# A running sum in one scan of 1,032 columns in place of eight of 128, and two ScalarE copies moved ahead in their step

### What is the reference?

```python
q = sigmoid(q); k = sigmoid(k)                                  # [B, H, L, 16]
sink_incoming   = normal / sum_d((q + EPS) * (cumsum(k, L) + EPS))
source_outgoing = normal / sum_d((k + EPS) * (cumsum(q, L) + EPS))
conserved_sink   = sum_d((q + EPS) * (cumsum(k * source_outgoing, L) + EPS)) / normal
conserved_source = sum_d((k + EPS) * (cumsum(q * sink_incoming, L) + EPS)) / normal
sink_allocation = sigmoid(conserved_sink)
cs = exp(conserved_source)
source_competition = cs / cumsum(cs, L) * normal
out = causal_dot_product(q * sink_incoming / normal, k, v * source_competition) * sink_allocation
```

### What does the change do?

Each of the eight segments gets a column of its own ahead of its 128 columns, which holds the carry; `gate`, the factor of the scan, is 0 in these columns and 1 elsewhere, so that one scan over 8 x 129 = 1,032 columns starts anew at each segment. The carry is copied into column 0 of the next source tile. What reads or writes q, k, the weighted ones or the sums skips that column. On ScalarE, the odd q and the copy of q and k are issued ahead of the wait for `cons_done` and of the allocation, and no longer behind them.

```diff
-        qk = sb("qk", [P, 2, 2 * DC, B, P])
+        qk = sb("qk", [P, 2, 2 * DC, B, P + 1])
-        cum = sb("cum", [P, 2 * DC, B, P])
-        carry = sb("carry", [P, 2, 2 * DC, B])
-        wtd = sb("wtd", [P, 2 * DC, B, P])
+        cum = sb("cum", [P, 2 * DC, B, P + 1])
+        gate = sb("gate", [P, 2 * DC, B, P + 1])
+        wtd = sb("wtd", [P, 2 * DC, B, P + 1])
...
                 if middle:
+                    act.wait_ge(S["qk_sig"], v + 1)
+                    if back:
+                        act.wait_ge(S["st_ps"], 2 * u + 2)
+                    nc.scalar.activation(q_odd[:].rearrange("p c b n -> p (c b) n"), qk[:, v % 2, 0:DC].rearrange("p c b n -> p (c b) n")[:, :, 1:],
+                                         ACT.Copy, scale=odd).then_inc(S["q_odd_done"], 1)
+                    if back:
+                        act.wait_ge(S["o_ps"], 2 * u + 2)
+                    nc.scalar.copy(qk_back[:].rearrange("p g b n -> p (g b) n"), qk[:, v % 2].rearrange("p g b n -> p (g b) n")[:, :, 1:]).then_inc(S["qk_copied"], 1)
                     act.wait_ge(S["cons_done"], v + 1)
                     if back:
                         act.wait_ge(S["fac_done"], v)
                     nc.scalar.activation(alloc[:], cons[:, 0], ACT.Sigmoid).then_inc(S["alloc_done"], 1)
-                    act.wait_ge(S["qk_sig"], v + 1)
...
-                    nc.scalar.activation(q_odd[:].rearrange("p c b n -> p (c b n)"), qk[:, v % 2, 0:DC].rearrange("p c b n -> p (c b n)"),
...
-                    nc.scalar.copy(qk_back[:].rearrange("p g b n -> p (g b n)"), qk[:, v % 2].rearrange("p g b n -> p (g b n)")).then_inc(S["qk_copied"], 1)
...
-                for g in range(2 * DC):
-                    for b in range(B):
-                        a = nc.vector.tensor_tensor_scan(cum[:, g, b, :], ones, src[:, g, b, :], carry[:, i, g, b:b + 1], ALU.mult, ALU.add)
-                a.then_inc(S[name], 1)
+                whole = lambda a: a.rearrange("p g b n -> p (g b n)")
+                nc.vector.tensor_tensor_scan(whole(cum[:]), whole(gate[:]), whole(src), zero[:, 0:1], ALU.mult, ALU.add).then_inc(S[name], 1)
                 dve.wait_ge(S[name], t + 1)
-                nc.vector.tensor_copy(carry[:, i], cum[:, :, :, P - 1]).then_inc(S["carry1" if i == 0 else "carry2"], 1)
+                nc.vector.tensor_copy(after[:, :, :, 0], cum[:, :, :, P]).then_inc(S["carry1" if i == 0 else "carry2"], 1)
```

More of the change, by code:

```diff
@@ L227, in flow_block @@
         x1 = sb("x1", [P, B, D])
-        names = """in_const in_raw w_high w_ready reset stats_in mv_in ve_in rstd_in mr_in off_in hn_in hT_ps hT_high
+        names = """ones_set in_const in_raw w_high w_ready reset stats_in mv_in ve_in rstd_in mr_in off_in hn_in hT_ps hT_high
             hT_low qk_ps v_ps qk_sig v_kept cum1 carry1 prod1 sums1 recip1 recip_n1 rT_ps rT_kept
@@ L250, in flow_block @@
         NCONST = 16 * 9
+        NRESET = 8
         def plain(eng):
@@ L539, in step @@
                     for g in range(2 * DC):
-                        a = nc.scalar.activation(qk[:, t % 2, g].rearrange("p b n -> p (b n)"), psum[:, 4 + g // 2, (g % 2) * NP:(g % 2 + 1) * NP],
+                        a = nc.scalar.activation(qk[:, t % 2, g, :, 1:], psum[:, 4 + g // 2, (g % 2) * NP:(g % 2 + 1) * NP].rearrange("p (b n) -> p b n", b=B),
                                                  ACT.Sigmoid, bias=bqk[:, g // DC, g % DC:g % DC + 1], scale=1.0)
@@ L549, in step @@
                     nc.scalar.activation(alloc[:], cons[:, 0], ACT.Sigmoid).then_inc(S["alloc_done"], 1)
-                    act.wait_ge(S["qk_sig"], v + 1)
-                    if back:
-                        act.wait_ge(S["st_ps"], 2 * u + 2)
-                    nc.scalar.activation(q_odd[:].rearrange("p c b n -> p (c b n)"), qk[:, v % 2, 0:DC].rearrange("p c b n -> p (c b n)"),
-                                         ACT.Copy, scale=odd).then_inc(S["q_odd_done"], 1)
-                    if back:
-                        act.wait_ge(S["o_ps"], 2 * u + 2)
-                    nc.scalar.copy(qk_back[:].rearrange("p g b n -> p (g b n)"), qk[:, v % 2].rearrange("p g b n -> p (g b n)")).then_inc(S["qk_copied"], 1)
                     act.wait_ge(S["cs_added"], v + 2)
@@ L605, in norm_x1, with scans @@
                 norm_rest("x1", 1, u)
-            def scans(t, i, src, name):
-                dve.wait_ge(S["reset"], 6)
-                for g in range(2 * DC):
-                    for b in range(B):
-                        a = nc.vector.tensor_tensor_scan(cum[:, g, b, :], ones, src[:, g, b, :], carry[:, i, g, b:b + 1], ALU.mult, ALU.add)
-                a.then_inc(S[name], 1)
+            def scans(t, i, src, after, name):
+                dve.wait_ge(S["reset"], NRESET)
+                whole = lambda a: a.rearrange("p g b n -> p (g b n)")
+                nc.vector.tensor_tensor_scan(whole(cum[:]), whole(gate[:]), whole(src), zero[:, 0:1], ALU.mult, ALU.add).then_inc(S[name], 1)
                 dve.wait_ge(S[name], t + 1)
-                nc.vector.tensor_copy(carry[:, i], cum[:, :, :, P - 1]).then_inc(S["carry1" if i == 0 else "carry2"], 1)
+                nc.vector.tensor_copy(after[:, :, :, 0], cum[:, :, :, P]).then_inc(S["carry1" if i == 0 else "carry2"], 1)
             def products(t, i, qkt, name):
                 for a in range(2):
-                    f = lambda v, n: v[:, n * DC:(n + 1) * DC].rearrange("p c b n -> p (c b n)")
-                    ins = nc.vector.scalar_tensor_tensor(f(prod[:, i], a), f(qkt, a), FLOW_EPS, f(cum, 1 - a), ALU.add, ALU.mult)
+                    f = lambda v, n: v[:, n * DC:(n + 1) * DC].rearrange("p c b n -> p (c b) n")
+                    ins = nc.vector.scalar_tensor_tensor(f(prod[:, i], a), f(qkt, a)[:, :, 1:], FLOW_EPS, f(cum, 1 - a)[:, :, 1:], ALU.add, ALU.mult)
                 ins.then_inc(S[name], 1)
-            nc.vector.memset(carry[:], FLOW_EPS).then_inc(S["reset"], 1)
+            nc.vector.memset(gate[:].rearrange("p g b n -> p (g b n)"), 1.0).then_inc(S["ones_set"], 1)
+            nc.vector.memset(qk[:, 0, :, :, 0], FLOW_EPS).then_inc(S["reset"], 1)
+            nc.vector.memset(wtd[:, :, :, 0], FLOW_EPS).then_inc(S["reset"], 1)
+            dve.wait_ge(S["ones_set"], 1)
+            nc.vector.memset(gate[:, :, :, 0], 0.0).then_inc(S["reset"], 1)
             norm_in(0)
@@ L664, in step @@
                     dve.wait_ge(S["qk_sig"], v + 1)
-                    nc.vector.tensor_tensor(wtd[:].rearrange("p g b n -> p (g b n)"), psum[:, 4:6, :].rearrange("p a n -> p (a n)"),
-                                            qk[:, v % 2].rearrange("p g b n -> p (g b n)"), ALU.mult).then_inc(S["weighted"], 1)
+                    nc.vector.tensor_tensor(wtd[:].rearrange("p g b n -> p (g b) n")[:, :, 1:], psum[:, 4:6, :].rearrange("p a (x n) -> p (a x) n", n=P),
+                                            qk[:, v % 2].rearrange("p g b n -> p (g b) n")[:, :, 1:], ALU.mult).then_inc(S["weighted"], 1)
                     dve.wait_ge(S["weighted"], v + 1)
@@ L671, in step @@
                         dve.wait_ge(S["carry2"], v)
-                    scans(v, 1, wtd, "cum2")
+                    scans(v, 1, wtd[:], wtd, "cum2")
                 if back:
@@ L697, in step @@
                         dve.wait_ge(S["sums1"], t)
-                    scans(t, 0, qk[:, t % 2], "cum1")
+                    scans(t, 0, qk[:, t % 2], qk[:, (t + 1) % 2], "cum1")
                 if front:
@@ L763, in _ @@
             nc.gpsimd.memset(state[:], 0.0).then_inc(S["s_added"], 1)
-            pool.wait_ge(S["reset"], 6)
+            pool.wait_ge(S["reset"], NRESET)
             pool.wait_ge(S["cs_added"], 1)
```

### Where does the old version spend its time?

One profiled execution on the slowest core, in us unless ns is written; L12 is line 12 of the kernel. 1 busy time (PEld: TensorE's weight loads), 2 busy tenths in 40 slices (PEclk: granted clock), 3 DMA queues, 4 the chain that ended last, 5 costly groups with the idle time before them and its releaser, 6 DMA issues.

```text
span 1862.1 us, 36732 instructions
## 1 busy us (share of the span) xinstructions
PE 1744.9 (94%) x13690; PEld 1484.1 (80%) x13690; DVE 1391.7 (75%) x3800; ACT 955.2 (51%) x2120; POOL 494.3 (27%) x511
## 2 busy tenths in 40 slices
PE   4899999995799999999999998999999999999997
PEld 3788888874688888888888887888888888888875
DVE  3799898975677777777777777777777777777772
ACT  1344444431455655566556664555566556655562
POOL 1122222222222222222332231223222332333221
PEclk8799899987789999999999999999999999999998
DMA  6100000002010000000000011100000000000000
GB/s 192 33 13 13 13 13 13 13 12 66 4 36 6 4 4 5 5 4 4 4 4 6 4 50 47 43 23 15 22 16 15 15 16 22 16 15 15 22 16 24
DMA packets 46193, 40.16 MB, mean 22 GB/s; under 512 B 11260, under 2 KB 44048, under 8 KB 46016
## 3 DMA queue, kind: packets, MB, share of 16 engines
q1 hardware_dynamic: 44928, 36.76, 6.4%
q10 hardware_dynamic: 1088, 1.05, 0.2%
HBM read 25.22 MB, written 8.39 MB: 18 GB/s over the span
## 4 chain that ended last, share of the span: by engine, by line
PE 60%; DVE 8%; issue 5%; ACT 1%; POOL 1%; DMA 0%; POOLq 0%; DVEq 0%; SPq 0%
PE psum L1103 12%; PE psum L1181 12%; PE psum L1191 9%; PE psum L1129 7%; PE psum L1157 6%; PE psum L1164 6%; PE psum L1136 3%; PE psum L1119 2%; PE psum L1143 2%; DVE t L1488 1%; DVE t L1489 1%; DVE kT L1517 1%; DVE r_wide L1552 1%; DVE hid L1595 1%; ACT gate L1398 1%
## 5 line engine op out<-in xcount | busy, mean ns | idle before, releaser
L1370 ACT ACTIVATE probs<-probs,nmax,rn 128x256 f32<-128x256 f32 x512 | 300.4, 589 | 136.6 <-DVE nmax L1537 136.6
L1710 POOL TENSOR_TENSOR rn<-ss,mhalf 128x8 f32<-128x8 f32 x64 | 162.5, 2539 | 711.9 <-DVE ss L1502 711.9
L1103 PE MATMUL psum<-wqkv,hT 128*128 128x512 f32 x1152 | 304.1, 409 | 4.8 <-DVE hT L1468 4.8
L1181 PE MATMUL psum<-h2T,w 128*128 128x256 f32 (+1 forms) x2112 | 284.8, 289 | 1.4 <-DVE h2T L1589 1.4
L1181 PEld LDWEIGHTS psum<-h2T,w 128*128 128x128 f32 (+1 forms) x2112 | 260.9, 188 | 8.6 <-issue 5.3
L1103 PEld LDWEIGHTS psum<-wqkv,hT 128*128 128x128 f32 x1152 | 210.6, 192 | 57.3 <-issue 10.6
L1529 DVE CUSTOM_DVE_ANT_0 probs<-psum,mask 128x256 f32<-128x256 f32 x512 | 195.8, 420 | 44.3 <-PE psum L1129 44.2
L1595 DVE SCALAR_TENSOR_TENSOR hid<-psum,b,gate 128x256 f32<-128x256 f32 x192 | 92.5, 482 | 167.6 <-ACT gate L1398 167.6
L1191 PE MATMUL psum<-w,hid 128*128 128x256 f32 (+1 forms) x768 | 193.6, 397 | 1.2 <-DVE hid L1595 1.2
L1398 ACT ACTIVATE gate<-psum,b 128x256 f32<-128x256 f32 x192 | 91.1, 475 | 197.8 <-PE psum L1181 188.3
L1191 PEld LDWEIGHTS psum<-w,hid 128*128 128x128 f32 (+1 forms) x768 | 136.0, 190 | 57.0 <-issue 42.1
(11 more groups left out here) (149 smaller groups left out, 3154.4 us busy)
## 6 DMA issues: line engine op xcount, KB each, us to landing
raw<-in_wqkv SPq DMA_DIRECT2D x3, 1536.0 KB, 7.2
x<-in_x SPq DMA_DIRECT2D x32, 128.0 KB, 2.1
tab<-in_tables SPq DMA_DIRECT2D x2, 2048.0 KB, 10.8
x_scratch<-f_x SPq DMA_DIRECT2D x16, 256.0 KB, 2.1
x1t<-x_scratch SPq DMA_DIRECT2D x16, 256.0 KB, 4.0
out<-x SPq DMA_DIRECT2D x16, 256.0 KB, 3.7
hs<-x SPq DMA_DIRECT2D x64, 63.5 KB
raw<-in_w SPq DMA_DIRECT2D x4, 640.0 KB, 5.5
```

Source lines behind the costliest of these rows:

```text
L1103: mm = nc.tensor.matmul(psum[:, bank, :], hT[:, b, a, c, 1 - c:1 - c + P], wqkv[:, m, c, j * INNER:(j + 1) * INNER], start=(n == 0), stop= ...
L1181: mm = nc.tensor.matmul(psum[0:n, UP_BANK[r], g * 256:(g + 1) * 256], w1[:, m, c, f0:f0 + n], h2T[:, a, c, :], start=(k == 0), stop=(k == 5))
L1370: a = nc.scalar.activation(one, one, ACT.Exp, bias=nmax[:, h:h + 1], scale=rn[:, b, h:h + 1], accum_out=psm[:, h:h + 1])
L1710: nc.gpsimd.tensor_tensor(rn[:, b, HEADS:2 * HEADS], ss[:, b, HEADS:2 * HEADS], mhalf[:, 0:HEADS], ALU.pow).then_inc(rnorm_k, 1)
```

### How long did it take before?

| what | before |
|---|---|
| time, median of 3 runs | 1871.57 us (1869.86 to 1872.58) |
| the profiled execution's own time | 1864.04 us |
| its span | 1862.1 us |
| TensorE matmul busy in the span | 1744.9 us (94%) |
| VectorE busy | 1391.7 us (75%) |
| ScalarE busy | 955.2 us (51%) |
| mean granted TensorE clock, share of full speed | 0.953 |

### What happened to the run time?

The edit saved 1.6% of the run time.

| what | before | with the change |
|---|---|---|
| time, median of the first 4 runs each | 1872.07 us | 1845.39 us (1829.03 to 1847.24) |
| ratio, 95% interval | 1 | 0.9837 (0.9808 to 0.9867) |
| profiled execution's own time | 1864.04 us | 1846.96 us |
| its span | 1862.1 us | 1845.0 us |
| mean granted TensorE clock in it | 0.953 | 0.956 |

The change makes the kernel 26.7 us faster in the medians and 17.1 us in the two profiled executions.

The account below looks back on a forecast made before the run. The prediction took the coupled, nearly full VectorE and TensorE to bound the flow stage, with TensorE's work capping the gain: 1.05 us in about 15 steps, 16 us off 1871.6, gives 1856 us, 1846 to 1865 in 8 of 10 cases.

Parts of the forecast that it names:

- the 15 steps that the forecast counted: Flow stage: 1.05 us taken off each of about 15 steps, 16 us in all; layers behind unchanged.
- The price of the long scan: VectorE, flow stage: one scan over 1,032 columns near 2.3 us against 3.11 for eight, 0.8 us less each.
- VectorE's part of a step shrinks by almost 2 us: Flow stage: two shorter scans give 1.6 us a step, and the ScalarE move ends a 0.38 us wait.
- the ScalarE move: Two copies go from between allocation and exponential into idle time; hT is copied sooner, ending VectorE's 0.38 us wait.
- The place of the lost part: What TensorE does not give back was to lengthen VectorE's wait for the spread ahead of the weighting.
- the cap by TensorE: Flow stage: TensorE's 22.3 to 22.9 us of work per step lets only 0.8 to 1.4 us come out.
- The term: Gain of one flow-stage step, taken as 1.05 us.
- The range: Whole kernel: 1846 to 1865 us in 8 of 10 cases, around 1856 us.
- The way to a slower kernel: Long scan gains nothing, 129-column segments cost five instructions 0.1 us each per step: 1879 us; slower given 0.05.

### Why was the prediction right about the cause and too small in the size?

The main cause of the measured outcome is that the loop through VectorE and TensorE, once round in each step of the flow stage, became 1.43 us shorter: 22.98 us before, 21.55 after, wherever TensorE's granted clock is 1.00. In the 15 steps that the forecast counted that is 21.5 us of the 26 measured (1870.5 to 1844.65 us in one set of runs, 1872.07 to 1845.39 in the other). In the two profiled executions the whole difference lies in the 14 inner steps of that stage: they took 334.23 and then 317.05 us, and the rest of the span 1527.9 and 1528.0. There the shorter step gives 14 of 1.43, 20.0 us, and 2.9 us of it went back, because more time was lost to the half clock (15.4 us in place of 12.5).

- **The price of the long scan was right.** It was put near 2.3 us, between 1.2 and 2.7; one scan of 1,032 columns took 2.36 to 2.38 us, eight of 128 took 3.11. If it has the 0.14 us fixed that products of 512 columns (683 ns) and weightings of 1,024 (1,225 ns) give, that is 2.15 ns a column (2.36 - 0.14, over 1,032), an estimate, beside 1.06 for those. The Trainium skill, in "DVE: opcode table, instruction layouts, handler registers and perf-mode slots", section "Datapath and trigger behaviour", says that the built-in scan runs at half throughput since it routes its previous result back; the traces agree, with 2.15 against 1.06 ns.
- **"VectorE's part of a step shrinks by almost 2 us" was right as a sum, and the loop got 1.43 of it.** The two scans came to 0.75 us each and the ScalarE move to 0.47. The plain scan counts in full: put back alone, it made the step 0.77 us longer. The weighted scan does not: put back alone it cost 0.24 us, though its own time grew by 0.78. After it VectorE must wait for TensorE's values before the second oT (the values times their allocation; 0.39 us where there was no wait). TensorE had these values 8.55 us after the start of the weighting, and with the change 8.45 us after it: a scan 0.75 us shorter brought them hardly sooner.
- **The place of the lost part was wrong.** The prediction had it in VectorE's wait for TensorE's spread ahead of the weighting, which was to grow; that wait stayed (27.6 us in 16 steps, then 27.2). The wait that grew at full clock stands before oT (3.5 us in the stage before, 9.6 after).
- **The ScalarE move was sized right as a wait and a little low as a gain.** It ended the 0.38 us that VectorE waited for hT, the normalised input that TensorE's matmuls for v take. The move alone made the step 0.47 us shorter: from the start of the instruction ahead of hT to that of hT it was 0.57 us in before and is 0.10 with the change, where hT starts before that instruction, of 0.18 us, has ended. The wait lay on the loop, for the matmuls for v had waited for the same hT (0.37 us).
- **The step that failed is the cap by TensorE: "Without its waits it still has 22.3 to 22.9 us of work in a step", from which 1.05 us per step was taken.** It took TensorE's busy time as work that cannot shrink. The two stretches that it was read from had granted clocks of 0.93 and 0.98, so their TensorE time held matmuls at half speed. At clock 1.00 a step of before has 21.50 us of it in 22.98, which by the same subtraction leaves 1.48. Nor is it a floor: with the same 247 matmuls TensorE is counted as busy for 21.06 us of the new step, and still idle for 0.49. The term measured 1.43 us at full clock, and 1.23 us as the mean of the 14 inner steps of the two traces (334.23 and 317.05 us).
- **The range left out what the clock does from one execution to the next.** The forecast was read from the trace of an execution of 1864.04 us, and its 16 us were taken off a median of 1871.6. From trace to trace the change is 17.1 us; that this is near 16 is luck, a term too small beside more half clock in the new trace. From median to median it is 26. Before's runs have mean clocks of 0.945 to 0.954 and those of after 0.954 to 0.966. How the remaining 4 or 5 us beyond 21.5 come about stays open, because before has only one traced execution, and a short one. What the seven traces of all kernels show is where times differ: what lies ahead of the 14 inner steps took 65.5 to 69.9 us in each and what lies behind them 1457 to 1462, the inner steps 317 to 340. So less half clock in these steps than in an ordinary execution of before is likely, and not shown.
- **The way to a slower kernel did not open.** It was to open if the long scan gained nothing and the extra columns made other instructions slower. Segments of 129 columns cost the weighting and the products nothing (1,224 and 683 ns, as before).

### What carries over to other kernels?

Joining short instructions on the engine that closes a loop is worth what reaches the next point where that engine meets another: of two equal savings of 0.75 us, one arrived whole and one to a quarter or a third. Ask for each saving which engine is next waited for, and how much ahead of it the other engine is. Read the work of an engine per step from steps at one clock, cut at the same instruction, and find out whether the execution that was traced is a short or an ordinary one of its kernel before a saving read from it is taken off a median.

### What did the runs show of the hardware?

The granted clock had two levels in the flow stage, 1.00 and 0.50, and fell for parts of the steps at places that differ between executions of the same kernel: of the 14 inner steps, 4, 6, 10, 12, 13 and 14 have such a part in one trace of the change, and 4, 6, 8, 12, 13 and 14 in the other. The fall at 328.6 us of the kernel after, in the view by stretches of one microsecond:

```profile
327.00:328.00 1.00, 1.00 (x32) 0.90 (x32) 0.65 (x4) 0.59 (x1) 0.15 (x1) 1.00 0.77 270
328.00:329.00 1.00, 0.47 (x14) 0.26 (x7) 0.96 (x5) 0.00 (x0) 0.84 (x3) 0.78 0.07 14
329.00:330.00 1.00, 1.00 (x7) 1.00 (x5) 1.00 (x2) 0.37 (x1) 0.11 (x1) 0.50 0.01 2
```

And what TensorE did ahead of it, from the timeline:

```profile
324.83 1.85 PE L326 MATMUL f_psum<-f_consts,f_prod 128*128 128x8 f32 x16
326.54 0.63 PE L297 MATMUL f_psum<-ident,f_hn 128*128 128x128 f32 x4
...
328.81 0.59 PE L331 MATMUL f_psum<-ident,f_nums 128*48 128x128 f32 x2 [0.53 <-DVE f_nums L734]
```

TensorE had been counted as busy almost without a gap, but with head sums of 8 columns and small transposes and scores, and then waited 0.53 us; the clock then stayed at half speed up to about 345.6 us. That wait is not what marks a fall: with the ScalarE move alone the clock fell at 181.6 us, and with the weighted scan put back at 129.8, each for some 17 us, and there TensorE had waited 0.18 and 0.16 us at the same place. Nor is it the kind of work, for the steps without a fall have the same. Of the 17 falls in the inner steps of before and after, 15 lie 15 to 18 us behind the start of the weighting, two 0.9 us behind it. Why one step has a fall and the next has none stays open. The Trainium skill, in "TensorE: Matmul & The Clock Gate", section "What's actually happening", names 1.2 and 2.4 GHz as the only two levels and the engine's recent activity as what chooses between them; the levels 0.50 and 1.00 agree.

Unexpected was what this does to comparisons. With the ScalarE move alone four of the five inner steps at full clock were 0.47 us shorter (the fifth 0.32), and the kernel took 1869.9 us, as much as before: in its traced execution 24.7 us of the inner steps went to the half clock, beside 12.5 us in that of before. With the plain scan put back the kernel took 1863.93 us, about 19 us more than with the change, of which 0.77 us in 15 steps are 11.6. That step length itself, by its place against the falls of the clock, decides how often they come is a guess which no run here isolates.
